# A top-1 mixture of experts inside a two-layer kernel: which operand of the experts' up product stays in TensorE

**Profile.** How to read it: one execution, slowest core, us unless ns; L and a number is a source line. 1 busy time by engine, 2 the same in 40 slices (tenths; PEclk the granted TensorE clock), 3 DMA queues, 4 the chain that set the end, 5 groups by cost and what they waited for, 6 DMA issues and landing times. The chain is left out here.

```text
span 1043.3 us, 28212 instructions
## 1 busy us (share of the span) xinstructions
PE 922.4 (88%) x9810; PEld 654.9 (63%) x9810; DVE 709.6 (68%) x1511; ACT 641.2 (61%) x1304; POOL 606.1 (58%) x1277
## 2 busy tenths in 40 slices
PE   6999999499989999439999999999999999953766
PEld 5888887289956666325666666666666666532554
DVE  4888887575434444237888888888888888825752
ACT  4777776322224444124788888888888888752552
POOL 4777776277725555564566667676666766434003
PEclk9999999699999999756999999999999999986999
DMA  8600000311122322134344434435443344201000
GB/s 313 281 3 2 3 3 2 109 53 52 52 77 82 83 82 70 46 106 132 115 150 125 143 119 139 135 124 155 128 142 118 118 135 125 75 22 58 13 3 21
DMA packets 66770, 96.84 MB, mean 93 GB/s; under 512 B 10706, under 2 KB 57426, under 8 KB 62162
## 3 DMA queue, kind: packets, MB, share of 16 engines
q1 hardware_dynamic: 61394, 84.00, 25.8%
q0 software_dynamic: 5248, 11.15, 3.3%
HBM read 57.60 MB, written 36.47 MB: 90 GB/s over the span
## 5 line engine op out<-in xcount | busy, mean ns | idle before, releaser
L1373 DVE TENSOR_REDUCE a_neg_max<-a_slot 128x4 f32<-128x1024 f32 x256 | 306.0, 1218 | 86.2 <-PE a_slot L1510 68.3
L1462 ACT ACTIVATE a_pT<-a_slot 128x1024 f32<-128x1024 f32 x256 | 255.4, 1025 | 8.4 <-PE a_slot L1510 5.0
L1543 PE MATMUL a_ps_o<-a_pT,a_v_pad 128*32 128x256 f32 x2048 | 137.9, 387 | 0.0
L1510 PE MATMUL a_slot<-a_k_stack,a_q_stack 62*128 62x256 f32 x1024 | 120.7, 317 | 5.9 <-DMA a_q_stack<-q_dram 3.9
L1510 PE MATMUL a_slot<-a_q_stack,a_k_stack 64*128 64x256 f32 x1024 | 114.4, 312 | 3.7 <-ACT a_pT L1462 1.9
L728 POOL DMA_INDIRECT y_rows<-m_total,m_token x80 | 76.8, 960 | 66.0 <-ACT m_total L881 52.1
L1510 PEld LDWEIGHTS a_slot<-a_k_stack,a_q_stack 62*128 62x128 f32 x1024 | 79.7, 192 | 48.3 <-issue 21.5
L1510 PEld LDWEIGHTS a_slot<-a_q_stack,a_k_stack 64*128 64x128 f32 x1024 | 75.4, 187 | 35.0 <-issue 23.5
L331 DVE TENSOR_TENSOR r_score<-ps_score,r_decay 128x512 f32<-128x512 f32 x128 | 81.4, 678 | 7.7 <-PE ps_score L490 7.6
L1543 PEld LDWEIGHTS a_ps_o<-a_pT,a_v_pad 128*32 128x32 f32 x2048 | 53.6, 109 | 45.8 <-issue 19.4
L830 DVE TENSOR_TENSOR m_hidden_e<-m_gate_e,m_banks 128x512 f32<-128x512 f32 x40 | 27.5, 688 | 76.5 <-ACT m_gate_e L876 76.5
(11 more groups left out here) (292 smaller groups left out, 2054.0 us busy)
## 6 DMA issues: line engine op xcount, KB each, us to landing
a_k_stack<-k_dram SPq DMA_DIRECT2D x64, 256.0 KB, 3.0
a_q_stack<-q_dram SPq DMA_DIRECT2D x64, 256.0 KB, 3.6
k_dram<-a_part SPq DMA_DIRECT2D x64, 128.0 KB, 2.3
q_dram<-a_part SPq DMA_DIRECT2D x32, 256.0 KB, 2.1
sorted_in<-h SPq DMA_DIRECT2D x10, 528.0 KB, 13.7
m_xe<-sorted_in SPq DMA_DIRECT2D x40, 132.0 KB, 2.2
expert_up<-in_eu_dram SPq DMA_DIRECT2D x1, 4096.0 KB, 24.9
out_dram<-e_x_plus_h SPq DMA_DIRECT2D x32, 128.0 KB, 2.1
```

The lines of the kernel that those rows point to most:

```text
L1373: nc.vector.tensor_reduce(neg_max[:, p, half, t, :, g], slots[SLOT_OF["m", j]][:].rearrange("p (c r) s -> p c r s", c=TILES), AX.X, ALU.ma ...
L1462: nc.scalar.activation(pT[:, j % PT_RING], slots[SLOT_OF["e", j]][:], ACT.Exp).then_inc(e_read, 1)
L1510: ins = nc.tensor.matmul(slot[:, tile * UT + r], weights[at, n, half, g * UT + r, of_weights].bitcast(F32R), moving[at, n, half, g * UT + ...
L1543: ins = nc.tensor.matmul(ps_o[q * APAD:(q + 1) * APAD, g // 2], v_pad[:, p, t, g * UNIT + q], pT[:, (2 * g + t) % PT_RING, q], start=g % 2 ...
```

**Old kernel.**

- median of 3 runs: 1046.87 us (1046.27 to 1047.94)
- span of the profiled execution, first to last instruction: 1043.3 us
- TensorE matmul, busy share of the span: 88%
- DVE, ScalarE, GpSimd: 68%, 61%, 58%
- mean granted TensorE clock over the span: 0.945 of full speed

**Computes.**

```python
def _L0_ffn_ref(hidden_states, w_router, gate_up_proj, down_proj, w_gate, w_up, w_down):
    E = 16; H = 128; F = 256; TOP_K = 1
    x = hidden_states.reshape(-1, h)
    logits = x @ w_router.T
    _, top_idx = jax.lax.top_k(logits, TOP_K)
    mask = jax.nn.one_hot(top_idx, E, dtype=logits.dtype).sum(axis=1)
    scores = jax.nn.sigmoid(logits) * mask
    masked_inputs = scores.T[:, :, None] * x[None, :, :]
    gate_up = jnp.einsum('eth,ehf->etf', masked_inputs, gate_up_proj)
    gate, up = jnp.split(gate_up, 2, axis=-1)
    expert_out = jnp.einsum('etf,efh->eth', up * jax.nn.silu(gate), down_proj)
    shared = jax.nn.silu(x @ w_gate.T) * (x @ w_up.T) @ w_down.T
    return (shared + expert_out.sum(axis=0)).reshape(b, s, h)
```

**Change tried.** The up product of a tile is now four products, one for each block of 128 of the expert's 512 up columns. The 128x128 block of weights is stationary and the transposed tokens move, so the result has the hidden numbers on the partitions, as the down product wants them. The transposes of the products and DVE's copies of them are gone. DVE now copies the two experts' 128x512 weights (SBUF to SBUF, at a register address) into one of two buffers of a fixed place, after the up product of turn t-2 is done; it reads the experts' numbers into registers every fourth turn, and its loop is written out for all 40 turns. The down product lags four turns instead of five, and so does ScalarE's copy of its result. The weight buffers take the place of two tables that are no longer used by then.

```diff
@@ mixture_phase, buffers
-        running = m.sbuf("m_running", [P, NE, NT])
-        same = m.sbuf("m_same", [P, NE, NT])
+        w_pair = m.sbuf("m_w_pair", [P, 2, PAIR, 2 * EF])
+        running, same = (w_pair[:, b].rearrange("p j (a t) -> p (j a) t", t=NT) for b in range(2))
...
-        hiddenT_e = same[:].rearrange("p e t -> p (e t)").rearrange("p (b j f s) -> p b j f s", b=2, j=PAIR, f=EB)
@@ DVE
             def gated_e(t, p, r):
                 after(dve, gate_e_done, t + 1)
-                after(dve, hiddenT_done, t - 1)
+                after(dve, ye_done, t - 1)
...
-            def copy_hiddenT(t, p, r):
-                after(dve, hiddenT_done, t + 1)
-                after(dve, ye_done, t - 1)
-                nc.vector.tensor_copy(hiddenT_e[:, p % 2], bank[4].rearrange("p (j f s) -> p j f s", j=PAIR, f=EB)
-                                      ).then_inc(hiddenT_copied, 1)
...
-            pipeline(dve, [(token_of_row, 1), (copy_hiddenT, 4), (gated_e, 2)], NX // PAIR, 2 * RING, RING)
+            dve_experts = {}
+
+            def copy_weights(t, p, r):
+                if t % RING == 0:
+                    pairs = range(t, min(t + RING, NX // PAIR))
+                    _, values = nc.values_load_multi_w_load_instructions(
+                        expert_i[0:1, PAIR * pairs.start:PAIR * pairs.stop], engines=[mybir.EngineType.DVE],
+                        min_val=0, max_val=NE - 1, skip_runtime_bounds_check_because=IN_RANGE)
+                    for n, pair in enumerate(pairs):
+                        dve_experts[pair] = values[n * PAIR:(n + 1) * PAIR]
+                after(dve, up_e_done, t - 1)
+                for j in range(PAIR):
+                    ins = nc.vector.tensor_copy(w_pair[:, p % 2, j], w_up[:, dve_experts[t][j]])
+                ins.then_inc(w_pair_done, 1)
+
+            dve.wait_ge(expert_done, 1)
+            pipeline(dve, [(copy_weights, 0), (token_of_row, 1), (gated_e, 2)], NX // PAIR, NX // PAIR, RING)
@@ ScalarE
-            pipeline(act, [(copy_xeT, 1), (copy_ye, 5), (gate_of_e, 2)], NX // PAIR, 2 * RING, RING)
+            pipeline(act, [(copy_xeT, 1), (copy_ye, 4), (gate_of_e, 2)], NX // PAIR, 2 * RING, RING)
@@ TensorE
-            UP_LAG, DOWN_LAG = 2, 5
+            UP_LAG, DOWN_LAG = 2, 4
...
             def up_e(t, p, r):
-                expert = experts[t]
                 after(pe, xeT_copied, t + 1)
+                after(pe, w_pair_done, t + 1)
                 after(pe, hidden_e_done, t - 1)
                 for j in range(PAIR):
-                    ins = nc.tensor.matmul(bank[PAIR * (p % 2) + j], xeT[:, p % 2, j], w_up[:, expert[j]], start=True, stop=True)
+                    for f in range(2 * EB):
+                        ins = nc.tensor.matmul(bank[PAIR * (p % 2) + j][:, f * P:(f + 1) * P],
+                                               w_pair[:, p % 2, j, f * P:(f + 1) * P], xeT[:, p % 2, j],
+                                               start=True, stop=True)
                 ins.then_inc(up_e_done, 1)
 
-            def transpose_hidden(t, p, r):
+            def down_e(t, p, r):
+                expert = experts[t]
                 if t == 0:
                     pe.wait_ge(shared_added, B)
                 after(pe, hidden_e_done, t + 1)
-                after(pe, hiddenT_copied, t)
-                for j in range(PAIR):
-                    for f in range(EB):
-                        ins = nc.tensor.transpose(bank[4][:, (j * EB + f) * P:(j * EB + f + 1) * P],
-                                                  hidden_e[:, p % 2, j, f * P:(f + 1) * P], ident[:])
-                ins.then_inc(hiddenT_done, 1)
-
-            def down_e(t, p, r):
-                expert = experts[t]
-                after(pe, hiddenT_copied, t + 1)
                 after(pe, ye_copied, t)
                 for j in range(PAIR):
                     for f in range(EB):
-                        ins = nc.tensor.matmul(bank[5][:, j * D:(j + 1) * D], hiddenT_e[:, p % 2, j, f],
+                        ins = nc.tensor.matmul(bank[5][:, j * D:(j + 1) * D], hidden_e[:, p % 2, j, f * P:(f + 1) * P],
                                                w_down[:, expert[j], f], start=f == 0, stop=f == EB - 1)
                 ins.then_inc(ye_done, 1)
...
-                for step, lag in ((transpose_hidden, 4), (transpose_xe, 1), (down_e, DOWN_LAG), (up_e, UP_LAG)):
+                for step, lag in ((transpose_xe, 1), (down_e, DOWN_LAG), (up_e, UP_LAG)):
```

More of the change, by code:

```diff
@@ L674, in mixture_phase @@
         hidden_e_done = m.sem("m_hidden_e_done")
-        hiddenT_done = m.sem("m_hiddenT_done")
-        hiddenT_copied = m.sem("m_hiddenT_copied")
+        w_pair_done = m.sem("m_w_pair_done")
         ye_done = m.sem("m_ye_done")
@@ L679, in mixture_phase @@
         stored = [m.sem(f"m_stored{i}") for i in range(RING)]
+        IN_RANGE = "the number is a sum of comparisons, so not below zero, and DVE takes its minimum with the last expert"
         block = m.ctx.enter_context(nc.Block())
@@ L709, in _ @@
             nc.gpsimd.memset(ones[:], 1.0).then_inc(tables, 1)
-            nc.gpsimd.memset(same[:], 1.0).then_inc(tables, 1)
+            nc.gpsimd.memset(same, 1.0).then_inc(tables, 1)
             pool.wait_ge(tables, 4)
@@ L772, in _ @@
             dve.wait_ge(total_read, 2)
-            flat = lambda a: a[:].rearrange("p e t -> p (e t)")
-            chained(nc.vector.tensor_tensor_scan(flat(running), flat(same), flat(total), 0.0, ALU.mult, ALU.add))
+            flat = lambda a: a.rearrange("p e t -> p (e t)")
+            chained(nc.vector.tensor_tensor_scan(flat(running), flat(same), flat(total[:]), 0.0, ALU.mult, ALU.add))
             def gate_rows(s, p):
@@ L927, in _ @@
             experts = {}
-            UP_LAG, DOWN_LAG = 2, 5
-            IN_RANGE = "the number is a sum of comparisons, so not below zero, and DVE takes its minimum with the last expert"
+            UP_LAG, DOWN_LAG = 2, 4
             def read_experts(first):
```

**Predicted.** The prediction took TensorE to bound the expert turns. It summed -15 us for 40 turns and about -2 us for the tail to -17 us, 1030, and predicted 1031 us, range 1027 to 1040.

**Effect.** Faster: a run takes 1.7% less time than it did.

The kernel after takes 1030.66 us, the median of 4 runs (1027.68 to 1033.41), against 1046.57 us before (1045.67 to 1047.94): a ratio of 0.983, interval 0.9807 to 0.9854. The change made it 15.9 us faster. The profiled execution spans 1026.6 us, against 1043.3 us before.

A forecast was written before the change was run, and what follows sets the result against it.

The forecast's parts named there:

- TensorE bounds the expert turns: Expert turns: TensorE sets their pace, being busy for all of 40.00 us between 340 and 380 us at clock 1.00.
- The price of a pass: TensorE's down product before the change: eight passes of 128 columns in 0.89 us, 0.111 us each.
- the new up product of sixteen passes: Up product on TensorE: sixteen passes of 128 columns at the down product's pitch, 1.78 us.
- swapping the operands: Up product on TensorE: sixteen short passes instead of four of 512 columns add 0.05 us a turn.
- The four transposes: Hidden-product transposes on TensorE in each expert turn: removing them takes 0.43 us off a turn.
- The turn: Distance of two down products in the expert stage: from 3.27 to about 2.89 us, 40 times.
- DVE's weight copies: Two copies a turn on DVE, 0.35 to 0.65 us each, which should hide as results are due a turn later.
- The register reads every fourth turn: DVE reading eight registers in line may hold the gating up by half a microsecond or more.
- the next limit: GpSimd in the expert turns needs 2.53 us a turn; a DVE that slows its scatters would set the pace.
- the tail: End of the expert stage: one turn of lag goes, until GpSimd's scatters bound it, about -2 us.
- The term of the turns: Expert turns: 40 x -0.38 = -15 us, all on the path.
- The way to end slower: DVE's register reads and copies stretch each turn by a serial chain to 3.4 us, 1052 us; slower had chance 0.05.

**Why the prediction was right.**

The prediction was 1031 us, range 1027 to 1040, and the kernel took 1030.66 us.

- TensorE bounds the expert turns, before and after. This was read from a window of 40 us in which TensorE was busy for 40.00 us at clock 1.00, and it held: after the change the same window shows 40.00 us again. No wait of TensorE for another engine is on record between 300 and 405 us in either kernel. The main cause of the gain is four transpose passes of 128 columns, those of the gated products, that TensorE no longer runs in each of 40 turns. With the four transposes put back into the new kernel, into a bank nobody reads, the turn went from 2.90 to 3.34 us and the gain vanished (1048.29 us against 1048.35 for the old kernel, ratio 0.9982 to 1.001). With three of the four taken out of the old kernel, the turn fell from 3.27 to 2.94 us, 0.11 us a transpose, and the next stage started 12.4 us earlier.
- The price of a pass was read from the distance of instruction starts, not from their durations. A matmul record of 128 columns lasts 0.27 us, as matmuls overlap; eight of them start within 0.89 us, 0.111 us each. By this pitch the new up product of sixteen passes was forecast at 1.78 us and took 1.79. The old one of four passes of 512 columns was put at 1.74 us; from matmul start to matmul start it is 355.26 - 353.54 = 1.72. So swapping the operands was forecast to cost 0.05 us a turn and costs 0.07, which is also what the turn with the transposes put back shows (3.34 us against 3.27). The four transposes were put at 0.43 us and are worth 0.44. The weight loads, four times as many in the up product, cost no more than those 0.07 us. The turn was forecast at 2.89 us and is 2.90.
- In float32 a product is two instructions here, of 0.43 us for 512 columns at granted clock 1.00, 0.86 us for the product, and a transpose is one instruction of 0.11 us for 128 columns. The Trainium skill, FP8 and Floating Point Precision, TensorE Precision Notes, says that true FP32 takes 4 passes through the array. The Trainium skill, TensorE: Matmul & The Clock Gate, Back-to-back issue gap, gives N / 2.4 ns + 2.5 ns as the gap of one matmul of N columns by itself, 0.216 us for 512; four times that is an estimate of 0.86 us from both pages, and the trace agrees. For a stream of weight loads and matmuls the same section of the Trainium skill gives 131 ns for 512 columns; four times that is an estimate of 0.52 us, with which the trace does not agree: the measured 0.86 us decides.
- DVE's weight copies hide. They were forecast, by an estimate for which the kernel before had no row, at 0.35 to 0.65 us each; the pair takes 0.76 us, DVE's work in a turn is 1.6 us of 2.90, and the gated products stand ready 1.27 us ahead of the down product. With the copies left out the turn stayed 2.90 us; with them made twice, 30.49 us of DVE work in 40, it stayed 2.90 us, and 0.41 us of that lead was left.
- The register reads every fourth turn, named as a possible loss of half a microsecond, show no cost: the turn is 2.90 us with them and without them.
- GpSimd, named as the next limit at 2.53 us a turn, came nearer than that: one of its two scatters runs beside DVE's copies and takes 1.08 to 1.11 us instead of 0.96, so scatters and gaps take 0.96 + 1.10 + 2 x 0.30 = 2.66 us of 2.90. It did not set the pace.
- The terms of the sum were off in opposite directions. Forecast were 15 us for forty turns and 2 us for the tail, 17 together; the stage gave 15.6. The term of the turns was too large: from the start of the first up product to the end of the last, 12.5 us were gained. Between these points only 38 turns had held transposes of the gated products, and 38 x 0.37 = 14.1 us; with the lag of four turns a down product (0.89 us) that used to follow the last up product now stands ahead of it, which the forecast did not count; and the operand swap costs its 0.07 us twice more. That leaves 13.0. The other 0.6 us (an estimate) went in the first two turns, at a low clock: from the first up product to the third they took 5.51 us before and 6.64 after, where the passes at their steady prices give 4.33 and 4.91. In the stretch from 298 to 300 us the granted clock was 1.00 before and 0.61 after; from 296 to 298 us it had been 0.50 and 0.53. The tail gave 3.0 us, one more than forecast. That the total came within a microsecond of 1031 is in part luck: the sum itself was 1030, and a term 2.6 us too large (15.2 against 12.6 with the start) stood beside one 1 us too small.
- The way to end slower, a serial chain through DVE that stretches the turn to 3.4 us, did not arise: DVE is idle for 1.47 us before its copies, waiting for TensorE. Doubling the copies, which puts another 0.9 us on that chain, did not stretch the steady turn either.

The clock in the first two turns was read, not tested. In the stretch from 298 to 300 us it was 0.50 to 0.74 in the four variants of the new kernel and 0.93 in the one of the old, one profiled execution each, so the low clock seems to go with the new order of work; why is open.

**What to carry to other kernels.**

When a product's result must be transposed before it can be the stationary operand of the next one, swap the operands of the first product: the count of streamed columns stays the same, the transposes go, and the swap with its added weight loads cost 0.07 us a turn here. Price it by the start-to-start pitch of the passes on TensorE in a window where that engine has no idle time, 0.111 us for 128 float32 columns here; the saving was four passes, 0.44 us, less 0.07 us, and neither leaving out the copies on DVE nor doubling them changed it. Those copies, 0.76 us a turn, hid in an engine that worked 19.84 us of 40. When a pipeline's lag is shortened, count what moves ahead of the last step as well as what leaves the tail: 2.5 us left the tail here, and a down product of 0.9 us moved ahead of the last up product.

**What the runs showed of the hardware that was not expected.**

DVE's copies from SBUF to SBUF lengthen GpSimd's indirect DMA instructions that run beside them. With no copies a scatter takes 0.96 us (maximum over 80: 0.966). With two copies a turn, 0.76 us together, the scatter that starts before they end and shares their last 0.27 us takes 1.08 to 1.11; with four, 1.6 us together, of which it shares about 1.05 us, 1.17 to 1.21 in most turns. The scatter of the same turn that runs beside none stays at 0.96. DVE's 0.69 us multiplication with an operand in PSUM did not show it: in the kernel before, the scatter beside it takes 0.96 us. The Trainium skill, SBUF — State Buffer, Who interferes with whom, says that a DVE copy in a 2-port mode takes a port pair that GpSimd shares, and that the second to come is blocked until it is done. The trace does not name the mode of the copies; it agrees that they collide. But the scatter loses only 0.21 to 0.25 us beside about 1.05 us of copies, so it is not held for as long as they last; the measurement decides.

TensorE's weight loads are on record for 40.00 of 40 us in the new kernel, where 27.82 us stood before, and the turn is still what the column passes take. A weight load that is busy all the time is not by itself a limit: its record of 0.19 us overlaps those of its neighbours, 0.111 us apart.
